# Global attention: the second head's probabilities turned in 32x32 blocks and moved by DMA in half of the steps

### Which function is being tuned?

```python
xn = layer_norm(x, ln_gamma, ln_beta)              # x: 16 x 512 x 128
q, k, v = heads(xn @ Wq), heads(xn @ Wk), heads(xn @ Wv)    # 16 heads of 64
att = jnp.einsum('bhid,bhjd->bhij', q, k) / DIM_HEAD ** 0.5
att = att + alibi_bias(S, N_HEADS)[None]           # -slope * |i - j|
p = jax.nn.softmax(att, axis=-1)
out = jnp.einsum('bhij,bhjd->bhid', p, v)
out = out.transpose(0, 2, 1, 3).reshape(B, S, INNER) @ Wo
x = x + out
# then: x + the stack of two windowed layers (L0_ffn_*), untouched by the change
```

### Which lines change?

In 8 of the 16 steps (1, 2, 4, 6, 8, 10, 12, 14; the others are `WHOLE`) the second head's probabilities no longer go through TensorE and PSUM. ScalarE writes them to `spun` with the blocks of 32 keys outermost, VectorE turns each query tile in place in 32x32 blocks (`turn_in_blocks`), and SyncE issues 16 DMAs from SBUF to SBUF (`move_blocks`), each of 32 partitions x 4 x 128 elements, that put the blocks where `mix` reads them (`moved`). The first head's transposes then go to the two PSUM banks in turn. In the whole steps TensorE turns both heads as before, and VectorE copies the second into `moved`. The 512 queries now stand in another order inside (groups of 32 outermost), so that ScalarE's and VectorE's copies and the scaling read or write in pieces of 32. The order of the query tiles and heads (`place`) and the orders of work of all engines are changed; on SyncE the side loads now stand between the store of the inverses and the load of `Rs`, and they are spread over 12 steps, not 8. The split of the stack's weights begins one step later. `prob`, `moved` and the first weights share one buffer.

```diff
@@ -78,7 +80,8 @@
     spare = sb("spare", [P, 1])
     rinv = sb("rinv", [P, 2, BLK])
     rinvT = sb("rinvT", [P, 2, BLK])
-    PT = sb("PT", [P, 2, PTN, S])
+    PT = sb("PT", [P, PTN, S])
+    spun = sb("spun", [P, 2, NT * S])
     Rs = sb("Rs", [P, S])
     oT = sb("oT", [P, OTN, S])
     stats = sb("stats", [P, TILES, 6])
...
@@ -145,6 +150,40 @@
 
         return NT + g if 0 <= g < 3 * NT else None
 
+    GROUPS = P // BLK
+
+    def place(g, q, h):
+
+        return 8 * g + 4 * (q // 2) + 2 * (1 - h) + q % 2
+
+    def whole(g):
+
+        return g in WHOLE
+
+    def wholes(g):
+
+        return sum(whole(i) for i in range(g))
+
+    def move_count(g):
+
+        return 16 * GROUPS * GROUPS * sum(not whole(i) for i in range(g % 2, g + 1, 2))
+
+    def blocks(g):
+
+        return spun[:, g % 2, :].rearrange("p (b q j) -> p b q j", q=NT, j=BLK)
+
+    def rows(g):
+
+        return spun[:, g % 2, :].rearrange("p (q k) -> p q k", q=NT)
+
+    def by_groups(row):
+
+        return row.rearrange("p (a q j) -> p q a j", a=GROUPS, q=NT)
+
+    def by_tiles(row):
+
+        return row.rearrange("p (q a j) -> p q a j", a=GROUPS, q=NT)
+
     def lump_slot(g):
 
         return g - NPAIR if NPAIR <= g < NPAIR + NT else None
@@ -188,20 +227,26 @@
         @block.sync
         def _(sp):
             load(sp)
+            def move_blocks(g):
+
+                sp.wait_ge(blocks_turned, NT * (g + 1 - wholes(g)))
+                if g >= 2:
+
+                    sp.wait_ge(pv_done, NT * (g - 1))
+                for a in range(GROUPS):
+                    for b in range(GROUPS):
+                        sp.dma_start(moved[b * BLK:(b + 1) * BLK, g % 2, :, a * P:(a + 1) * P],
+                                     spun[a * BLK:(a + 1) * BLK, g % 2, :].rearrange("r (k b c) -> r b k c", b=GROUPS, c=P)[:, b])\
+                            .then_inc(blocks_moved[g % 2], 16)
+
             for g in range(G):
+                if not whole(g):
+                    move_blocks(g)
 
                 sp.wait_ge(rinv_turned, g + 1)
                 for i in range(P // BLK):
                     sp.dma_start(r_rows[g % 2, :, i * BLK:(i + 1) * BLK],
                                  rinvT[i * BLK:i * BLK + 2 * NT, g % 2, :]).then_inc(r_written, 16)
-                sp.wait_ge(r_written, P // BLK * 16 * (g + 1))
-                if g >= 1:
-
-                    sp.wait_ge(out_scaled, g)
-                rows = r_rows[g % 2].rearrange("(h q) t -> h (q t)", h=2)
-                for h in range(2):
-                    sp.dma_start(Rs[h * DH:(h + 1) * DH, :], rows[h:h + 1, :].broadcast_to([DH, S]))\
-                        .then_inc(r_spread[g % 2], 16)
                 if g < len(side.parts):
                     side.part(sp, g)
                 if NPAIR <= g < NPAIR + 6:
@@ -209,6 +254,14 @@
 
                         sp.wait_ge(x_low, NB)
                     side.third(sp, g - NPAIR)
+                sp.wait_ge(r_written, P // BLK * 16 * (g + 1))
+                if g >= 1:
+
+                    sp.wait_ge(out_scaled, g)
+                inverse = r_rows[g % 2].rearrange("(h q) t -> h (q t)", h=2)
+                for h in range(2):
+                    sp.dma_start(Rs[h * DH:(h + 1) * DH, :], inverse[h:h + 1, :].broadcast_to([DH, S]))\
+                        .then_inc(r_spread[g % 2], 16)
             for spread in r_spread:
                 sp.wait_ge(spread, 16 * G)
             sp.wait_ge(loaded.wo, 16)
@@ -265,7 +318,7 @@
                     pe.wait_ge(k_low, g + 1)
                 for i, (a, b) in enumerate(((qh, kh), (qh, kl), (ql, kh))):
                     for h in range(2):
-                        n = 8 * g + 2 * q + h
+                        n = place(g, q, h)
                         if i == 0 and n >= SC_BANKS:
 
...
@@ -274,20 +327,42 @@
                         if i == 2:
                             ins.then_inc(score_done[h], 1)
 
-            def turn(g, k, h):
+            def turn(g, k):
                 if not 0 <= g < G:
                     return
-                if g == 0 and k == 0:
+                n = NT * g + k
+                bank = 0 if whole(g) else n % 2
+                if n == 0:
                     pe.wait_ge(v_copied, NT)
                 if k == 0:
-                    pe.wait_ge(exp_done, 8 * g + 7 + h)
-                if NT * g + k >= 1:
-
-                    pe.wait_ge(pt_copied[h], NT * g + k)
+                    pe.wait_ge(exp_done, place(g, NT - 1, 0) + 1)
+                if whole(g):
+                    if n > k:
+                        pe.wait_ge(pt_copied[0], n - 1 if k == 0 else n)
+                    elif k:
+                        pe.wait_ge(pt_copied[0], k)
+                elif k == 1 and g >= 1 and whole(g - 1):
+                    pe.wait_ge(pt_copied[1], NT * wholes(g))
+                else:
+                    pe.wait_ge(pt_copied[0], n if k == 0 and whole(g - 1) else n - 1)
                 for q in range(NT):
-                    ins = nc.tensor.transpose(pt_ps[:, h, q * P:(q + 1) * P],
-                                              prob[:, g % 2, NT * h + q, k * P:(k + 1) * P], ident[:])
-                ins.then_inc(turned[h], 1)
+                    ins = nc.tensor.transpose(pt_ps[:, bank, q * P:(q + 1) * P],
+                                              prob[:, g % 2, q, k * P:(k + 1) * P], ident[:])
+                ins.then_inc(turned[0], 1)
+
+            def turn_blocks(g, k):
+                if not (0 <= g < G and whole(g)):
+                    return
+                if k == 0:
+                    pe.wait_ge(exp_done, place(g, NT - 1, 1) + 1)
+                    if g >= 1:
+                        pe.wait_ge(pt_copied[0], NT * g)
+                elif wholes(g) or k:
+                    pe.wait_ge(pt_copied[1], NT * wholes(g) + k)
+                for q in range(NT):
+                    ins = nc.tensor.transpose(pt_ps[:, 1, q * P:(q + 1) * P],
+                                              rows(g)[:, q, k * P:(k + 1) * P], ident[:])
+                ins.then_inc(turned[1], 1)
 
             def next_scores(g, q):
                 if 1 <= g < G:
@@ -298,15 +373,18 @@
                     return
                 n = NT * g + k
                 pe.wait_ge(pt_copied[0], n + 1)
-                pe.wait_ge(pt_copied[1], n + 1)
+                if whole(g):
+                    pe.wait_ge(pt_copied[1], NT * wholes(g) + k + 1)
                 if k == 0:
+                    if not whole(g):
+                        pe.wait_ge(blocks_moved[g % 2], move_count(g))
                     pe.wait_ge(v_copied, NT * (g // NT + 1))
                     if g >= 1:
 
                         pe.wait_ge(out_scaled, g)
-                for h in range(2):
+                for h, turned_rows in enumerate((PT[:, n % PTN, :], moved[:, g % 2, k, :])):
                     c = (2 * (g % NPAIR) + h) * DH
-                    ins = nc.tensor.matmul(o_ps[ROWS[h], :], V[:, k, c:c + DH], PT[:, h, n % PTN, :],
+                    ins = nc.tensor.matmul(o_ps[ROWS[h], :], V[:, k, c:c + DH], turned_rows,
                                            start=(k == 0), stop=(k == NT - 1))
...
@@ -383,34 +461,34 @@
                     project_values(q + 1, pt_ps[:, q % 2, :])
 
             for K in range(0, 17):
-                turn(K - 1, 1, 1)
                 next_scores(K, 2)
                 next_scores(K, 3)
                 next_values(K - 1)
-                turn(K - 1, 2, 0)
-                turn(K - 1, 2, 1)
+                turn(K - 1, 2)
+                turn_blocks(K - 1, 2)
                 next_keys(K - 1)
-                turn(K - 1, 3, 0)
-                turn(K - 1, 3, 1)
+                turn(K - 1, 3)
+                turn_blocks(K - 1, 3)
                 mix(K - 1, 0)
-                if K - 1 == G - 1:
+                if K == G:
                     output_pair(6)
                 mix(K - 1, 1)
                 mix(K - 1, 2)
                 mix(K - 1, 3)
                 next_scores(K + 1, 0)
                 next_scores(K + 1, 1)
-                if K - 1 == 1:
+                if K == 2:
                     pe.wait_ge(k_low, 4)
                     turn_tokens(1)
                 output_tokens(K - 1)
                 if K == G - 1:
                     for p in range(6):
                         output_pair(p)
-                turn(K, 0, 0)
-                turn(K, 0, 1)
+                turn(K, 0)
+                turn_blocks(K, 0)
                 next_queries(K)
-                turn(K, 1, 0)
+                turn(K, 1)
+                turn_blocks(K, 1)
             output_pair(NPAIR - 1)
...
@@ -450,18 +528,28 @@
             def exponential(g, q, h):
                 if g >= G:
                     return
-                n = 8 * g + 2 * q + h
+                n = place(g, q, h)
                 act.wait_ge(biased_done, n + 1)
-                if g == 1 and n == 8:
+                if n == 8:
 
                     act.wait_ge(w_low, len(SPLITS))
```

(207 more changed lines are left out.)

### What did one profiled run look like?

The page is one execution under the profiler, slowest core; times in us unless marked ns, Lnnn a source line. Parts: engine busy times, 40 slices in busy tenths (PEclk is TensorE's granted clock), DMA queues, the critical chain, the costliest instruction groups (busy, mean ns, idle before and its releaser), DMA issues. The chain is left out here.

```text
span 441.9 us, 10032 instructions; the slowest of 8 cores (437.8 to 441.9 us)
## 1 busy us (share of the span) xinstructions
PE 403.7 (91%) x3257; PEld 285.1 (65%) x3257; DVE 348.7 (79%) x1214; ACT 306.8 (69%) x830; POOL 159.6 (36%) x157
## 2 busy tenths in 40 slices
PE   3899989999999999999998888888989898998996
PEld 1356656666666865675566556766777777776785
DVE  2686677777778667868863589999999999999964
ACT  2677686667678566857753356867989898989752
POOL 1540015000000000000000378887868778888620
PEclk9999999999999999999999999999999999999999
DMA  6302303122111011101100011030201020201011
GB/s 160 125 8 77 81 30 78 30 52 57 37 29 48 22 31 48 49 0 51 49 24 25 1 24 25 3 85 3 48 8 45 7 56 6 56 8 32 22 36 37
DMA packets 21911, 17.83 MB, mean 40 GB/s; under 512 B 10806, under 2 KB 16100, under 8 KB 21860
## 3 DMA queue, kind: packets, MB, share of 16 engines
q1 hardware_dynamic: 21440, 16.93, 14.8%
q10 hardware_dynamic: 420, 0.26, 0.3%
HBM read 11.94 MB, written 0.59 MB: 28 GB/s over the span
## 5 line engine op out<-in xcount | busy, mean ns | idle before, releaser
L587 DVE CUSTOM_DVE_ANT_0 biased<-sc_ps,dist 128x512 f32<-128x512 f32 x128 | 83.8, 684 | 17.2 <-PE sc_ps L272 17.2
L463 ACT ACTIVATE prob<-biased,negmax 128x512 f32<-128x512 f32 x128 | 91.4, 719 | 3.5 <-DVE negmax L587 3.5
L493 ACT ACTIVATE PT<-pt_ps 128x512 f32<-128x512 f32 x64 | 37.9, 592 | 58.9 <-PE pt_ps L288 55.5
L288 PE MATMUL pt_ps<-ident,prob 128*128 128x128 f32 x512 | 68.5, 275 | 2.2 <-DVE PT L635 1.3
L288 PEld LDWEIGHTS pt_ps<-ident,prob 128*128 128x128 f32 x512 | 58.1, 141 | 14.9 <-issue 4.7
L978 POOL MEMSET w_kT<- 128x512 f32 x1 | 0.5, 525 | 175.2 <-POOLq L152 175.2
L635 DVE COPY PT<-pt_ps 128x512 f32<-128x512 f32 x64 | 44.0, 687 | 23.4 <-PE pt_ps L288 21.6
L309 PE MATMUL o_ps<-PT,V 128*64 128x512 f32 x256 | 59.9, 601 | 1.2 <-DVE PT L635 0.8
L1576 ACT ACTIVATE w_prob<-w_biased,w_negmax 128x128 f32<-128x128 f32 x128 | 49.8, 396 | 14.9 <-DVE w_negmax L1809 14.9
L1033 POOL TENSOR_TENSOR w_prob<-w_prob,w_rinv 128x512 f32<-128x512 f32 x32 | 35.4, 1107 | 20.0 <-DVE w_rinv L1818 19.3
L309 PEld LDWEIGHTS o_ps<-PT,V 128*64 128x64 f32 x256 | 16.4, 136 | 32.5 <-issue 21.0
(11 more groups left out here) (219 smaller groups left out, 983.4 us busy)
## 6 DMA issues: line engine op xcount, KB each, us to landing
Rs<-r_rows SPq DMA_DIRECT2D x32, 128.0 KB, 3.0
w_V_even<-w_V SPq DMA_DIRECT2D x28, 128.0 KB, 2.3
r_rows<-rinvT SPq DMA_DIRECT2D x64, 1.0 KB
l_rope<-in_c_rope_dram SPq DMA_DIRECT2D x2, 512.0 KB, 5.2
xnT<-in_L_ffn_wqkv_dram SPq DMA_DIRECT2D x3, 256.0 KB, 3.4
spare_third<-in_L_ffn_wqkv_dram SPq DMA_DIRECT2D x3, 256.0 KB, 3.1
l_w<-in_L_ffn_w_dram SPq DMA_DIRECT2D x2, 341.0 KB
prob<-in_L_attn_Wv_dram SPq DMA_DIRECT2D x2, 256.0 KB, 9.5
```

What stands on the lines that cost most here:

```text
L288: ins = nc.tensor.transpose(pt_ps[:, h, q * P:(q + 1) * P], prob[:, g % 2, NT * h + q, k * P:(k + 1) * P], ident[:])
L463: nc.scalar.activation(prob[:, g % 2, i, :], biased[:, n % BIASED, :], ACT.Exp, bias=negmax[:, n % 16:n % 16 + 1], scale=-1.0, accum_out=s ...
L493: nc.scalar.activation(PT[:, 0, n % PTN, :], pt_ps[:, 0, :], ACT.Copy).then_inc(pt_copied[0], 1)
L587: nc.vector.tensor_tensor_reduce(out=biased[:, n % BIASED, :], in0=sc_ps[:, n % SC_BANKS, :], in1=dist[:, c:c + S], scale=slope(head), sca ...
```

### How fast was the old version?

| | us |
|---|---|
| median of 3 runs | 455.82 |
| the three runs | 456.33, 443.51, 455.82 |
| the profiled execution | 443.77 |
| its span, slowest core | 441.9 |
| spans of the 8 cores | 437.8 to 441.9 |

### What was expected?

The prediction took TensorE to bound global attention: 16.5 us of transposes removed would give 427 us from 443.5; about a third off for waits leaves 11 to 12 us, so 432 us, range 424 to 445.

### Faster or slower?

Change in run time: +4.7%.

The changed kernel takes 464.1 and 465.6 us where the kernel before takes 443.5 and 444.9 us in the same comparison: the ratio is 1.0466, with a 95% interval of 1.0365 to 1.0566. (In some executions one die of the chip runs at a lower clock and takes some per cent longer; the times and ranges given here leave those out.)

A forecast was written before the change was run, and what follows sets the result against it.

The forecast's parts named there:

- TensorE bounds the kernel there, busy for all of a stretch at the full clock: In global attention, TensorE's matmuls are busy for all 24.00 us of a 24 us stretch, VectorE 18.05, ScalarE 17.45.
- a load of 9.6 us on VectorE and 9.3 on ScalarE in a step of 12.8 leaves room down to 10.7: In a moved step, VectorE and ScalarE work beside TensorE; their fixed orders let waits through, taking about a third off.
- 16 transposes are 2.1 us, 16.5 us in all, of which 11 to 12 remain: One head's transposes leave TensorE in 8 steps: 8 x 2.1 = 16.5 us, less about a third for waits.
- The block transposes cost as much as the copies: On VectorE in a moved step, four 128x512 block transposes replace four copies of 689 ns at equal cost, an estimate.
- The moves take about 6.7 us to issue and fit in: On SyncE, 16 moves issue in about 6.7 us, 9 to 10 with landing; their reader comes over a step later.
- The way to the other side: moved steps that wait 3 us for late moves: Late moves or inverses on SyncE cost 8 x 3 us, about 452 us; slower by over 2% had chance 0.12.

### Why was the prediction wrong?

The prediction was 432 us, faster by 2.6%; it came out at 464 to 466, slower by 4.7%.

**The main cause is the new order of work, which the prediction gave no price at all.** The change writes the fixed lists of VectorE and ScalarE anew, so that the second head's probabilities come early enough to be turned and moved. With every step whole, so that no block is turned by VectorE or carried by DMA and each engine has just the work of before, the kernel took 463.0 us against 444.1, and 14.5 us a steady step (from one scaling of the product to the next) against 12.8. With both lists put back as well and the rest of the change kept (the new layout of the queries, the copy of the second head into its own two-step buffer, TensorE's new list, the side loads' new place), the step was 12.8 us again and the kernel took 439.2 us, a single time. Putting the two heads in turn, which that run had too, made no difference alone: 14.4 us a step. With only one list put back the step was 14.9 (VectorE's) or 17.5 us (ScalarE's). So the cost is in how the two lists mesh; one move within the changed kernel, the first copy of the second head's bank further forward, took 0.6 us off the whole steps and put 1.0 us on the moved ones, the 8 in which the blocks go by DMA.

The account: 444.1 before; +18.9 with all of the change but every step whole (463.0), which is some 24 for the two lists less the 5 that the rest of the change gives back (439.2 with the lists back); -4.9 when 8 steps then lose the second head's transposes and nearly all the DMAs are left out (458.1); +6.8 for the DMAs (464.9, the mean of 464.1 and 465.6).

Point by point:

- *TensorE bounds the kernel there, busy for all of a stretch at the full clock.* True as read, but the step then taken failed: that a load of 9.6 us on VectorE and 9.3 on ScalarE in a step of 12.8 leaves room down to 10.7. Three quarters of the second head's transposes left out in 8 steps of the kernel before, a saving of 12.5 us of TensorE's time, gave 3 to 5 us, and a pair of steps fell by 0.5 us where TensorE had 1.6 us less to do. So something else keeps a step at about 12.5 us once TensorE has less to do. A chain of waits through ScalarE and VectorE, just below TensorE's own work and hidden by it, would do that; which one it is the trace doesn't show.
- *16 transposes are 2.1 us, 16.5 us in all, of which 11 to 12 remain.* The transposes were sized right, the yield was not: with 240 of them out, in 15 steps (31 us by the prediction's own price), and the DMAs of all but one step left out, the new order takes 440 to 446 us, no less than before, and 13.0 us a step. TensorE is busy for only 11.5 of the 13.0 there, so it no longer sets the step. ScalarE, busy for 9.4, waits for VectorE's bias, which waits for scores that stand behind the whole product with V in TensorE's list. What 16 transposes less gave was from 14.5 to 13.0 us, part of what the new lists had cost. And with moved and whole steps in turn, as in the change, it gave less still, 4.9 us for 8 steps where all 15 gave 20.9. There VectorE does most of a moved step's block transposes within the whole one (busy for 11.6 of 15.2 us, and for 8.3 of 13.0 in the other), which may be the reason but was not tested.
- *The block transposes cost as much as the copies.* Right: 706 ns against 678 for a copy of the second head. The Trainium skill, page "Vector Engine (DVE) Microarchitecture Reference", section "The reshape front-end and per-opcode configuration", says of the transpose that it sustains one element a cycle in each lane; the 512 elements in 706 ns, beside a copy of the same size at nearly the same time, agree with next to no extra cost.
- *The moves take about 6.7 us to issue and fit in.* Mis-sized: 10.3 us for 16, 600 ns each and not 418, because the price was taken from stores of another shape. That they fit in held in the steady stretch: without the DMAs its steps are 13.0 and 15.2 us, as with them. It failed at both ends. Early, while the stack's tables load on the same queue, VectorE waits 7.7 us in two steps for the inverses on the slowest core (other cores have less of it, down to none); in the last moved step the product with V waits for the moves, and that stretch takes 9.6 us in place of 7.1 on six of the eight cores. In all the DMAs cost 6.8 us on the slowest core and 3.7 on the mean of the eight; how much of that is the clock was not separated.
- *The way to the other side: moved steps that wait 3 us for late moves.* The slower outcome was named, the mechanism was not: with every step whole, and so no moves at all, most of the loss stays (463.0 us). Moved steps took 13.0 us, and it was the whole ones, which the prediction took as untouched, that went from 12.8 to 15.2.

TensorE's clock made it somewhat worse: the mean granted clock of the eight cores was 0.974 to 0.992 in the profiled execution, and 0.995 to 1.000 before. On the slowest core a stretch in which TensorE was busy for only 10.1 of 14.9 us was followed by a whole step at a mean granted clock of 0.82, that is partly at 1.2 and not 2.4 GHz, which took 17.05 us; the same 79 matmuls at full clock took 15.18. The kernel before kept the full clock through all its steps; in its steady ones TensorE was busy for 12.8 of 12.8 us. The Trainium skill, page "TensorE: Matmul & The Clock Gate", section "Part 1: The HAM clock gate", has the clock pass at either half or full rate by how busy the engine has lately been; the trace agrees in direction, with a granted clock of 0.82 behind the stretch that was a third idle.

What stays open: why just the two old lists mesh, which single instruction of the new ones is the worst, and what in the rest of the change gains 5 us. The new lists were not run in the old layout. Moved steps under the old lists were not tried, so it isn't shown whether the idea could pay at all; the small yield of fewer transposes in the old order, 3 to 5 us for 96 of 128, against the 6.8 us that the DMAs cost under the new one, speaks against it.

### What carries over to other kernels?

An engine that is busy for 100% of a stretch bounds it, but says nothing of how close the next bound is; the busy shares of the others don't say it either: here steps stayed at 12.5 to 13.0 us with TensorE relieved and VectorE and ScalarE each a fifth to a quarter idle. Before counting on saved work, leave the work out and time that: here it showed 3 to 5 us where 12.5 were counted. And when a diff rewrites the order of fixed queues, price the order as a change of its own, in the steps that it is said not to touch as well: all steps left in the old way under the new lists is one line of edit and gave 18.9 us of a loss of 20.8. The same kind of run showed a gain too: the change without its two new lists took 439.2 us, less than the kernel before.

### What did the hardware show that was not expected?

Issuing a DMA of 32 partitions x 4 pieces of 512 bytes held SyncE for 600 ns (587 on another core), twice the 295 ns (median) of the small stores of the inverses, so the issue and not the transfer (2.0 us to land, median) sets the pace of 16 such moves at 10.3 us.
